# A decoder block's self-attention mask, added as four 32-row products a fill

## What was changed

The mask of a fill is written by four products of 32 rows each, in the same strip of 32 partitions from which the fill's own products read. Product q writes columns 32q to 32q+31 of each of the 4 maps, on all 128 output partitions: its stationary operand is a 32x128 block of a new constant `tri` and its moving one is a 32x32 block of the identity, repeated 4 times. So a fill has four mask products of 128 columns in place of one of 512 columns. The constant grows from 128x128 to 128x4x128 float16, and each strip holds a copy. What is added to the scores is the same.

```diff
-        mask4 = sb("mask4", [P, P], F16)
+        tri = sb("tri", [P, P // SLOTS, P], F16)
...
-            for dst, src in ((id16, "id16"), (cos, "cos"), (sin, "sin"), (mask4, "mask4"),
+            for dst, src in ((id16, "id16"), (cos, "cos"), (sin, "sin"), (tri, "tri"),
...
                 o = score_bank(t, "e", b, f)
+                r = slice(SLOTS * (f % 4), SLOTS * (f % 4) + SLOTS)
                 if t is A:
-                    pe.matmul(o.rearrange("p (j n) -> p j n", j=NI), id16[:],
-                              mask4[:].unsqueeze(1).to_broadcast([P, NI, P]), start=True, stop=False,
-                              skip_group_check=True)
-                r = slice(SLOTS * (f % 4), SLOTS * (f % 4) + SLOTS)
+                    for q in range(P // SLOTS):
+                        pe.matmul(o.rearrange("p (j n) -> p j n", j=NI)[:, :, q * SLOTS:(q + 1) * SLOTS], tri[r, q, :],
+                                  id16[r, r].unsqueeze(1).to_broadcast([SLOTS, NI, SLOTS]), start=q == 0, stop=False,
+                                  skip_group_check=True)
                 for j in range(NI):
                     c = NI * (f // 4) + j
...
-        "mask4": np.where(n[:, None] > n[None, :], 4.0, 0.0).astype(np.float16),
+        "tri": np.where(n[None, None, :] > (n[:, None] % SLOTS + SLOTS * np.arange(P // SLOTS)[None, :])[:, :, None],
+                        4.0, 0.0).astype(np.float16),
```

## What the kernel has to compute

```python
add_mask = jnp.triu(jnp.ones((s, s), x.dtype), k=1)      # +1 above the diagonal, not -inf
def sdpa(qh, kh):
    scores = jnp.einsum('bhqd,bhkd->bhqk', qh, kh) * scaler + add_mask
    p = jax.nn.softmax(scores, axis=-1)
    return jnp.einsum('bhqk,bhkd->bhqd', p, v)
out = sdpa(q1, k1) - lam * sdpa(q2, k2)
```

## Baseline

| what | value |
|---|---|
| median of 3 runs | 823.73 us (822.2 to 824.17) |
| span of the profiled execution | 822.2 us |
| its TensorE matmuls (PE) | 754.9 us busy (92%), 7442 instructions |
| its VectorE (DVE) | 520.6 us busy (63%) |
| its ScalarE (ACT) | 489.4 us busy (60%) |
| its GpSimd (POOL) | 310.4 us busy (38%) |
| masks, L979, 128x512 | 128 products, 50.7 us busy, mean 396 ns |
| products of the exponential's maps for self-attention, L985, 32x128 | 512 products, 51.6 us busy, mean 221 ns |
| exponentials of self-attention, L551 on ACT | 128, 74.8 us busy, mean 596 ns |
| maxima, L707 on DVE | 128 of A and 128 of C, 84.8 and 84.3 us busy, mean 688 and 694 ns |

### One profiled run, no edit

How to read it: one execution, slowest core, us unless ns; L and a number is a source line. 1 busy time by engine, 2 the same in 40 slices (tenths; PEclk the granted TensorE clock), 3 DMA queues, 4 the chain that set the end, 5 groups by cost and what they waited for, 6 DMA issues and landing times. The chain is left out here.

```text
span 822.2 us, 19613 instructions
## 1 busy us (share of the span) xinstructions
PE 754.9 (92%) x7442; PEld 497.1 (60%) x7442; DVE 520.6 (63%) x1191; ACT 489.4 (60%) x914; POOL 310.4 (38%) x480
## 2 busy tenths in 40 slices
PE   6888999999999999998789899989999999999993
PEld 4454555555555555554546455667887878878652
DVE  3347688888888888875469775754444444444353
ACT  2345677777777877774345554545555556555343
POOL 3124345555555555554201871003232232232222
PEclk9998899999999999999999999999999999999997
DMA  4333121323132332100035774412332332323321
GB/s 126 92 78 47 33 46 47 78 48 78 46 80 46 78 47 47 28 14 14 2 107 162 232 247 149 162 56 40 52 46 47 47 49 50 47 46 46 66 96 64
DMA packets 72264, 59.38 MB, mean 72 GB/s; under 512 B 43248, under 2 KB 67056, under 8 KB 72176
## 3 DMA queue, kind: packets, MB, share of 16 engines
q1 hardware_dynamic: 65024, 48.79, 23.7%
q0 software_dynamic: 7152, 9.34, 6.9%
HBM read 31.04 MB, written 18.68 MB: 60 GB/s over the span
## 5 line engine op out<-in xcount | busy, mean ns | idle before, releaser
L1405 POOL DMA_INDIRECT acc<-y_sb,xin x39 | 60.5, 1552 | 216.5 <-ACT y_sb L1473 216.5
L1726 PE MATMUL ps<-wr,xr_hi 128*128 x624 | 129.3, 299 | 0.0
L1444 ACT ACTIVATE th<-ps 128x384 f32<-128x384 f32 (+1 forms) x118 | 58.0, 491 | 109.9 <-PE ps L1726 105.0
L1726 PE MATMUL ps<-xg_hi,wsh 128*128 128x512 f16 x320 | 102.7, 383 | 4.8 <-DVE xg_lo L1591 4.8
L707 DVE TENSOR_REDUCE a_qs<-ps 128x4 f16<-128x512 f32 x128 | 84.8, 688 | 18.1 <-PE ps L968 18.0
L707 DVE TENSOR_REDUCE c_qs<-ps 128x4 f16<-128x512 f32 x128 | 84.3, 694 | 16.2 <-PE ps L968 14.9
L1726 PE MATMUL ps<-wr,xr_lo 128*128 x312 | 93.4, 299 | 0.0
L551 ACT ACTIVATE a_pt<-ps 128x512 f32<-128x512 f32 x128 | 74.8, 596 | 26.0 <-PE ps L985 23.2
L1598 DVE SCALAR_TENSOR_TENSOR th<-th,ps 128x384 f32<-128x384 f32 (+1 forms) x118 | 65.3, 553 | 34.2 <-ACT th L1444 34.1
L551 ACT ACTIVATE c_pt<-ps 128x512 f32<-128x512 f32 x128 | 69.8, 602 | 18.2 <-PE ps L985 17.6
L1685 DVE COPY ht<-ps 128x512 f16<-128x512 f16 x39 | 16.6, 425 | 93.7 <-PE ps L1805 93.7
(11 more groups left out here) (207 smaller groups left out, 1689.8 us busy)
## 6 DMA issues: line engine op xcount, KB each, us to landing
wst<-in_wx SPq DMA_DIRECT2D x30, 640.0 KB, 4.7
xs<-zero SPq DMA_DIRECT2D x13, 387.0 KB, 4.6
xin<-xs SPq DMA_DIRECT2D x39, 129.0 KB, 2.1
acc<-x_row SPq DMA_DIRECT2D x4, 512.0 KB, 4.1
x_row<-acc SPq DMA_DIRECT2D x8, 256.0 KB, 5.0
out<-x_row SPq DMA_DIRECT2D x8, 256.0 KB, 2.1
x_row<-in_x SPq DMA_DIRECT2D x1, 1536.0 KB, 8.7
wst<-in_wqkvT SPq DMA_DIRECT2D x1, 768.0 KB, 5.0
```

The lines of the kernel that those rows point to most:

```text
L1405: pool.indirect_dma_start(acc, bass.IndirectOffsetOnAxis(ap=row, axis=0), y_sb[:, n % 2, :], None, compute_op=ALU.add).then_inc(f_acc, 16)
L1444: act.activation(th[:, k % 2, 0:n], gate[:, k % 2, 0:n], ACT.Silu, scale=1.0 / WSCALE).then_inc(f_th, 1)
L1726: ins = pe.matmul(o, l[x], r[y], start=(first and n == 0), stop=(last and n == m - 1), skip_group_check=not (first and last))
```

## Timing with the edit

The kernel now needs 3.6% more time.

The changed kernel takes 855.0 us (median of 4 runs, 849.41 to 864.97) against 823.95 us of the kernel before: the ratio is 1.0355, with a 95% interval of 1.0295 to 1.0416. The ratio and the interval leave out the slowest of the four runs, which took over 1.5% longer than the fastest. The kernel is slower by 3.5%, though each mask product now covers a quarter of the array's rows and TensorE has no more columns to stream.

What follows compares the result with a forecast made beforehand. No engine was the bound by a wide margin; TensorE, busy 140.4 of 150 us, was mostly the awaited one. Saving 0.7 us a sequence, 11 us over 16, less perhaps 0.5 us at the start, gave 813 us, range 803 to 823.

Steps and rivals of the forecast that it cites:

- a mask in the strip takes 0.24 us instead of 0.32 and runs beside its neighbours: Masked self-attention fills: four strip products beside the neighbour strip's save TensorE 0.18 us a fill, 1.4 us a sequence.
- 0.7 us of it shows in a sequence: Attention pipeline: of TensorE's 1.4 us saved a sequence, 0.7 us shortens the time, 11 us over 16 sequences.
- the time that VectorE and ScalarE waited for TensorE: 150 us attention stretch: waits of 4.6 and 7.8 us, 12.4 together, about 1.5 us for each of some eight sequences.
- the clock holds in the likeliest case: Attention stretch of 150 us: TensorE's granted clock, 1.00 before, is taken to stay; chance of a faster kernel 0.76.
- the strongest way to a slower kernel: Attention pipeline: TensorE less busy and waiting more, its clock falls in parts, about 832 us; chance of slower 0.12.
- The larger constant, 0.5 us at the start: Kernel start: the larger mask constant costs perhaps 0.5 us.
- The mixture of experts was untouched: Mixture of experts: the change leaves this part as it was.

## Review

### Why the prediction was wrong

**The main cause.** The changed kernel is slower because TensorE's granted clock falls to its lower level, 1.2 GHz, in most iterations of the attention pipeline, and it falls because the mask no longer goes over the whole array. The mean clock went from 0.977 to 0.916, and the time from 823.95 to 855.0 us. With the one mask product of the kernel before cut into four, all still over 128 rows, the clock was 0.959 to 0.983 and the kernel took 827.15 us, a ratio of 1.002 to the kernel before. With the full-array product put back ahead of the strip masks the clock between 100 and 340 us was 1.00 again, where the changed kernel has 0.87. And with the mask's products left out altogether the clock was 0.913 and the kernel was slower than before by 1.7% (0.6 to 2.9%), with less to do. That more waiting is not what decides rests on the pair of kernels told below.

**That a mask in the strip takes 0.24 us instead of 0.32 and runs beside its neighbours, which saves TensorE 0.18 us a fill: right.** The first map followed the first strip mask after 0.23 us, and the next fill's mask began 0.02 us after that map; before, it began 0.34 us after. Two fills with their neighbours took 0.91 us instead of 1.32 where the next fill started early, and over a whole iteration at the full clock TensorE was busy for 18.88 us instead of 19.98, 1.1 us less against 1.4 forecast. The Trainium skill (TensorEngine Tiling (Array Packing), Key Properties) has it that a change of tiling mode drains TensorE and that tiles run independently. The traces fit both. At a change of mode, in the kernel before, a full-array mask started 0.15 us after the last strip product (which started at 206.69 us, the mask at 206.84), where strip products of one strip start 0.06 us apart; and products of different strips started 0.01 to 0.02 us apart, beside each other.

**That 0.7 us of it shows in a sequence: too large.** An iteration at the full clock takes 20.79 us against 21.21, so 0.42 us show, about 6 us over the 15 intervals instead of the 11 us forecast. VectorE is busy for 18.5 of the 20.8 us, and its work didn't change. The forecast leaned on the time that VectorE and ScalarE waited for TensorE, 12.4 us in a stretch of 150 us, and took the stretch for eight sequences; at 21.2 us each it holds seven, and the waits come to 1.75 us a sequence and not 1.5. That slip doesn't bear on the sign.

**That the clock holds in the likeliest case: this is the step that failed.** The prediction took the granted clock of 1.00 in the middle of the attention as a property of the stretch, and left a lower clock to its sentence on the strongest way to a slower kernel, at 832 us and a chance of 0.12. The direction of that sentence came true; its size did not. Its reason, that TensorE would be less busy and wait more, describes the changed kernel rightly (85% busy in the masked fills, 95% before) but the runs show that the clock falls without it too. A low stretch turned an iteration of 20.79 us into one of 23.63, 2.8 us more, in most of the iterations: 12 of the 15 intervals between restackings ran below the full clock, and 1 before. A mean clock of 0.916 over 849.2 us means 2 x (1 - 0.916) x 849.2 = 143 us at half level; before, it was 38 us. The span grew by 27.0 us; with the 6 us that the overlap saves, the clock cost an estimated 33 us for 105 us more at the lower level, and the range ended at 823 us.

**More waiting is not needed for the fall.** In the changed kernel the clock falls at 225.9 us, right behind a pause of 0.39 us that the kernel before doesn't have at this place; but the iteration from 243.48 us has the same pause and the same busy time up to it (5.07 of 5.95 us) and keeps the clock. Two kernels with an extra product of 256 columns ahead of each fill's mask, one with strip masks and one with the full-array mask, take 21.90 and 21.84 us for an iteration at the full clock, and TensorE is busy for 95% of it in both, also in the 3.5 us ahead of a fall in the one and at the same place in the other. The one with strip masks had a clock of 0.89 between 100 and 340 us and took 862.65 to 882.88 us; the other had 1.00 and took 835.37 to 841.28. The Trainium skill (TensorE: Matmul & The Clock Gate, Why this matters for your kernels) names long pauses between bursts of matmuls as what takes the clock away. Here the longest pause that the timeline of the changed kernel names between 220.9 us and the fall is 0.39 us, and at equal busy shares the clock fell in one kernel and held in the other. So pauses alone don't explain this case, and the measurement decides.

**The larger constant, 0.5 us at the start.** The first restacking copy came 0.9 us later, at 32.8 us. That is not shown to be the constant's doing: the clock from 15 to 32 us was 0.70 instead of 0.90, and in the kernel with strip masks in half the fills, which loads the old constant and the new one, the same copy came at 30.2 us, ahead of the 31.9 us before. The mixture of experts was untouched, as forecast: its matmul groups have the same counts and nearly the same durations.

**What stays open.** The runs show which masks keep the clock and which don't; by what measure the chip judges the array's work they don't show. How much of the changed kernel's fall is due to its pauses, on top of the masks' rows, is not separated. Nor was a mask tried that keeps 128 rows but has its operands or its columns arranged as the strip masks have. With strip masks in only half the fills an iteration with a fall takes longer (25.2 to 26.5 us in the middle instead of 23.6): by their mean clocks it spends 10 to 14 us at the lower level instead of 6.6, and each of these microseconds costs some 0.4 us in both kernels. Why the clock stays low longer there is open too. A better mixture was not looked for.

### What to carry to other kernels

A product over the whole array can be worth more than its result: where TensorE's busy time says 94% but much of it is 24 or 32 rows deep, a wide product may be what holds the granted clock at its full level, and narrowing or dropping it can slow the kernel. So read PEclk beside the busy share, and before such a change look, in the stretch in question, at how much of the work goes over all rows, and not only at how long each product takes. When the clock falls after a change, compare an iteration at the full clock with its counterpart first: it shows what the change does by itself (here 0.42 us less), and the rest is the clock's.

### What the runs showed of the hardware

- At the same busy share of TensorE (95% of an iteration of 21.9 us at the full clock), and with a product of 256 full-array columns ahead of each mask in both, the granted clock between 100 and 340 us was 1.00 with masks of 128 rows and 0.89 with masks of 32 rows.
- Between 100 and 340 us the clock was 0.85 without a mask, 0.87 with strip masks, 0.89 with strip masks and 256 full-array columns a fill, 0.91 with strip masks in half the fills and the full-array mask in the rest, 1.00 with strip masks and 512 full-array columns, and 1.00 with the full-array mask, as one product, as four, and with 256 columns more.
- Products of different strips start out of the order of the program: a mask product of the next fill started at 221.19 us, ahead of maximum products (221.24 and 221.30 us) that the program puts before it.
- Strip masks in half the fills cost as much as in all of them (856.75 and 855.0 us, each against its own runs of the kernel before: ratios 1.04 and 1.0355).
